# 16x8-head attentions: the next norm's turn behind the scores, its store first on ScalarE, and VectorE's copy of the second quad between two pairs of maxima

**Profile.** The page is one execution under the profiler, slowest core; times in us unless marked ns, Lnnn a source line. Parts: engine busy times, 40 slices in busy tenths (PEclk is TensorE's granted clock), DMA queues, the critical chain, the costliest instruction groups (busy, mean ns, idle before and its releaser), DMA issues. The chain is left out here.

```text
span 2072.8 us, 50134 instructions
## 1 busy us (share of the span) xinstructions
PE 1663.2 (80%) x14781; PEld 1328.5 (64%) x14781; DVE 1333.6 (64%) x4094; ACT 1070.3 (52%) x3602; POOL 907.2 (44%) x1065
## 2 busy tenths in 40 slices
PE   5688468999999984587388887399958888864999
PEld 4455347888888864477266565288845555554888
DVE  3488785666666643013478886677737999857665
ACT  1466115666676751244277775044427777722444
POOL 5488443333333333644366664111169999620000
PEclk9999999999999995799599999599978999976999
DMA  6233010000000001464000000000000000000000
GB/s 250 64 90 91 27 52 4 2 0 0 0 0 0 0 1 40 118 163 136 24 11 9 9 8 5 0 1 0 0 13 17 17 15 15 9 1 3 13 11 14
DMA packets 66449, 63.80 MB, mean 31 GB/s; under 512 B 9920, under 2 KB 51792, under 8 KB 65968
## 3 DMA queue, kind: packets, MB, share of 16 engines
q1 hardware_dynamic: 63344, 56.40, 9.4%
q0 software_dynamic: 3008, 6.19, 0.9%
HBM read 53.28 MB, written 9.27 MB: 30 GB/s over the span
## 5 line engine op out<-in xcount | busy, mean ns | idle before, releaser
L1256 ACT ACTIVATE a_prob<-bank,a_neg_max 128x128 f32<-128x128 f32 x1024 | 292.5, 421 | 35.8 <-DVE a_neg_max L1035 35.4
L875 ACT ACTIVATE a_prob<-bank,a_neg_max 128x128 f32<-128x128 f32 x512 | 180.8, 379 | 126.8 <-DVE a_neg_max L799 126.8
L1171 PE MATMUL bank<-ident,a_prob 128*128 128x128 f32 x1024 | 167.4, 287 | 69.7 <-DVE a_probT L1042 60.6
L1035 DVE TENSOR_REDUCE a_neg_max<-bank 128x4 f32<-128x512 f32 x256 | 163.9, 682 | 69.0 <-PE bank L1161 69.0
L1171 PEld LDWEIGHTS bank<-ident,a_prob 128*128 128x128 f32 x1024 | 112.1, 143 | 119.4 <-ACT a_prob L1256 73.8
L855 POOL TENSOR_TENSOR a_prob<-a_prob,a_rden 128x512 f32<-128x512 f32 x128 | 130.6, 1040 | 127.4 <-DVE a_rden L837 127.3
L1004 POOL TENSOR_TENSOR a_qk_rstd<-a_qk_var,minus_half 128x32 f32<-128x32 f32 x32 | 173.9, 5436 | 18.0 <-DVE a_normed L1074 17.0
L172 POOL TENSOR_TENSOR a_ln_rstd<-a_ln_var,minus_half 128x1 f32<-128x1 f32 x96 | 53.1, 554 | 222.4 <-DVE a_ln_var L167 222.4
L799 DVE TENSOR_REDUCE a_neg_max<-bank 128x4 f32<-128x512 f32 x128 | 82.5, 686 | 102.4 <-PE bank L714 99.1
L1898 DVE TENSOR_TENSOR mlp_act<-bank,mlp_sil 128x512 f32<-128x512 f32 x128 | 88.3, 689 | 80.9 <-ACT mlp_sil L1864 52.0
L1266 ACT ACTIVATE a_probT<-bank 128x512 f32<-128x512 f32 x128 | 82.3, 643 | 104.4 <-PE bank L1171 104.4
(11 more groups left out here) (375 smaller groups left out, 4675.1 us busy)
## 6 DMA issues: line engine op xcount, KB each, us to landing
mlp_w_slot<-in_f_w1b SPq DMA_DIRECT2D x46, 258.0 KB, 2.7
m_mb<-running_max_rows SPq DMA_DIRECT2D x32, 256.0 KB, 3.2
f_w<-in_experts SPq DMA_DIRECT2D x64, 64.0 KB, 1.7
a_cv<-in_ctxT SPq DMA_DIRECT2D x64, 64.0 KB, 1.8
mlp_x_slot<-expert_rows SPq DMA_DIRECT2D x46, 64.5 KB, 2.3
X<-in_x SPq DMA_DIRECT2D x4, 512.0 KB, 5.9
ctxT<-in_ctxT SPq DMA_DIRECT2D x1, 2048.0 KB, 11.4
f_w<-in_f_w SPq DMA_DIRECT2D x1, 2048.0 KB
```

The lines of the kernel that those rows point to most:

```text
L875: ins = nc.scalar.activation(prob[:, h, odd, i * P:(i + 1) * P], R.bank[2 + odd][:, i * P:(i + 1) * P], ACT.Exp, bias=neg_max[:, odd, i:i ...
L1035: V.tensor_reduce(neg_max[:, q, :], sc, AX.X, ALU.max, negate=True).then_inc(s["maxed"], 1)
L1171: mm = T.transpose(R.bank[TURN_BANK][:, i * P:(i + 1) * P], prob[:, d, q, i * P:(i + 1) * P], R.ident[:, :])
L1256: ins = nc.scalar.activation(prob[:, d, q, i * P:(i + 1) * P], R.bank[2 + q][:, i * P:(i + 1) * P], ACT.Exp, bias=neg_max[:, q, i:i + 1])
```

**Starting point.**

| what | value |
|---|---|
| median of three runs | 2076.91 us (2074.51 to 2078.12) |
| the profiled execution: time, span | 2074.55 us, 2072.8 us |
| busy share of the span: TensorE, VectorE, ScalarE, GpSimd | 80%, 64%, 52%, 44% |
| kind 2, 1100 to 1200 us: busy us of TensorE, VectorE, ScalarE, GpSimd | 87.32, 82.39, 75.32, 64.46 |
| kind 3, 1700 to 1800 us: the same | 85.80, 90.64, 76.90, 86.68 |
| granted TensorE clock in both stretches | 1.00 |

**Reference program.**

```python
x = x + _L2_xattn_ref(_layernorm(x), ctx, ...)   # 16 heads of 8
x = x + _L2_ffn_ref(_layernorm(x), ...)
x = x + _L3_xattn_ref(_layernorm(x), ctx, ...)   # the same, q and k normalised per head
...
def _L2_xattn_ref(x, y, Wq, bq, Wk, bk, Wv, bv, Wo, bo):
    Q, K, V = ...                                # (B, 16, 128, 8)
    attn = softmax(einsum('bhxe,bhye->bhxy', Q, K) * scale)
    ctx = einsum('bhxy,bhye->bhxe', attn, V)
    return ctx @ Wo + bo
```

**Modification.** It reorders stages in the loops of kind 2 and kind 3, and nothing else. On TensorE the next norm's turn comes directly behind the scores, ahead of the first part of the values, where it stood behind the turn of quad 1. On ScalarE its store comes ahead of the exponentials of quads 0 and 1. On VectorE the copy of quad 1 comes behind the maxima of quads 0 and 1, with those of quads 2 and 3 behind it. All waits inside the functions stay.

```diff
-   # VectorE, both kinds
-   (row_max(0, 1, 2), S), (copy_prob(1), S + 1), (row_max(3), S), ...
+   (row_max(0, 1), S), (copy_prob(1), S + 1), (row_max(2, 3), S), ...
    # TensorE
-   (scores, S), (values(0), S + 2), (turn_prob(1), S + 1),
-   (turn_norm, NT), (values(1), S + 2), (turn_prob(2), S + 1)] + ...
+   (scores, S), (turn_norm, NT), (values(0), S + 2), (turn_prob(1), S + 1),
+   (values(1), S + 2), (turn_prob(2), S + 1)] + ...
    # ScalarE, both kinds
-   (exp(0, 1), S), (store, NT), (exp(2), S), ...
+   (store, NT), (exp(0, 1), S), (exp(2), S), ...
```

More of the change, by code:

```diff
@@ L1103, in _ @@
                     run_ticks(dve, B, 1, [
-                        (row_max(0, 1, 2), S), (copy_prob(1), S + 1), (row_max(3), S), (evac_v, S + 1),
+                        (row_max(0, 1), S), (copy_prob(1), S + 1), (row_max(2, 3), S), (evac_v, S + 1),
                         (residual, S + 4), (normalise, NT - 1), (copy_prob(3), S + 1), (normalise_heads, S + 2)])
@@ L1107, in _ @@
                     run_ticks(dve, B, 1, [
-                        (of_two(row_max(0, 1, 2)), S), (of_two(copy_prob(1)), S + 1), (of_two(row_max(3)), S),
+                        (of_two(row_max(0, 1)), S), (of_two(copy_prob(1)), S + 1), (of_two(row_max(2, 3)), S),
                         (of_two(evac_v), S + 1), (of_two(normalise), NT - 1), (of_two(residual), S + 4),
@@ L1217, in _ @@
                 run_ticks(pe, B, 1, [
-                    (scores, S), (values(0), S + 2), (turn_prob(1), S + 1),
-                    (turn_norm, NT), (values(1), S + 2), (turn_prob(2), S + 1)] +
+                    (scores, S), (turn_norm, NT), (values(0), S + 2), (turn_prob(1), S + 1),
+                    (values(1), S + 2), (turn_prob(2), S + 1)] +
                     front + [(values(2), S + 2), (turn_prob(3), S + 1), (values(3), S + 2), (project_out, S + 3),
@@ L1279, in _ @@
                     run_ticks(act, B, 1, [
-                        (exp(0, 1), S), (store, NT), (exp(2), S), (copy_prob(2), S + 1), (exp(3), S),
+                        (store, NT), (exp(0, 1), S), (exp(2), S), (copy_prob(2), S + 1), (exp(3), S),
                         (copy_prob(0), S), (evac_q_k, Q)])
@@ L1283, in _ @@
                     run_ticks(act, B, 1, [
-                        (of_two(exp(0, 1)), S), (of_two(store), NT), (of_two(exp(2)), S),
+                        (of_two(store), NT), (of_two(exp(0, 1)), S), (of_two(exp(2)), S),
                         (of_two(copy_prob(2)), S + 1), (of_two(exp(3)), S), (of_two(copy_prob(0)), S),
```

**Effect.** The kernel now needs 0.81% more time.

The changed kernel takes 2091.55 us (median of six runs, 2089.97 to 2094.13) where the kernel before, run beside it, took 2074.47 us. The ratio is 1.0081, with a 95% interval of 1.0068 to 1.0094: 17 us slower. The profiled execution took 2092.47 us with a span of 2090.7 us.

The account below looks back on a forecast made before the run. The prediction took both loops to be bound by a ring of waits, not one full engine: 2077 + 30 (kind 3) + 8 (kind 2) = 2115, taken as 2113 us because some delay may fall into gaps; range 2094 to 2127.

Parts of the forecast that it names:

- The wait itself: TensorE, kind 3: the moved turn waits for ScalarE's evacuation of bank 0, so the values start some 1.24 us late.
- Kind 2, +8 us: Kind 2 loop: exponentials of quad 2 released about 0.3 us later, delaying quad 3's copy and turn; 26 ticks, +8 us.
- Kind 3, +30 us: Kind 3 loop: everything up to the copy of quad 3 comes 1.2 us later each tick; some 25 ticks, +30 us.
- the row of small work: VectorE, kind 3: small stages between the last maximum and the copy of quad 3, on the ring; no size given.
- the ring that the prediction named: Kind 3: VectorE's maxima, copies and small work, then TensorE's turn of quad 0 and scores; a tick of 8.73 us.
- The way to the other side: Early evacuations spare the turn its wait; each tick 0.15 us shorter, about 2069 us; faster by over 0.2% given 0.06.

**Why the prediction was right in its direction and too large.**

The main cause of the measured 17 us: the moved turn of the next norm waits, in each tick, until ScalarE has evacuated the PSUM bank that the turn writes, and all of TensorE's work behind it waits with it (1.05 us of idle time in kind 3, 0.49 in kind 2); so quad 1 is turned and copied late, and the two maxima that the change puts behind that copy pass the delay on to the exponentials of quad 2 and to the copy of quad 3. It takes both parts. With the turn moved alone the kernel took 2074.5 us, with VectorE's new order alone 2075.14, against some 2075 before; with both of them and ScalarE's old order 2094.04. With all three new orders, but the turn in a bank that it need not wait for, it took 2070.68.

The forecast was 2113 us, with a range of 2094 to 2127; 2091.55 was measured, 2.5 us below the range.

**The wait itself: right.** The prediction said that in kind 3 the moved turn waits for ScalarE's last evacuation of the previous tick, and that the values behind it start 1.24 us late. Measured from the start of the scores they start at 2.50 us (1714.19 - 1711.69) where it was 1.07 (1708.47 - 1707.40), so 1.43 late. The signal took longer than assumed: the turn begins 0.3 us after the evacuation, not 0.05.

**Kind 2, +8 us: right in size and path, with one error in between.** The forecast was +0.3 us a tick, because the maximum of quad 2, now behind the copy of quad 1, releases the exponentials of quad 2 later, and the copy of quad 3 hangs on them. The ticks went from 7.95 to 8.31 us, the attention from 239.8 to 247.5 us, +7.7. The path shows in the timeline, first of the kernel before, then of the changed one:
```profile
1165.17 1.89 DVE L1035 TENSOR_REDUCE a_neg_max<-bank 128x4 f32<-128x512 f32 x3 [0.65 <-PE bank L1161]
...
1168.15 1.20 ACT L1256 ACTIVATE a_prob<-bank,a_neg_max 128x128 f32<-128x128 f32 x4
...
1170.59 0.69 DVE L1042 COPY a_probT<-bank 128x512 f32<-128x512 f32 x1 [0.54 <-PE bank L1171]
```
```profile
1167.21 1.29 DVE L1035 TENSOR_REDUCE a_neg_max<-bank 128x4 f32<-128x512 f32 x2 [0.65 <-PE bank L1161]
...
1169.38 0.69 DVE L1042 COPY a_probT<-bank 128x512 f32<-128x512 f32 x1 [0.88 <-PE bank L1171]
...
1170.70 1.14 ACT L1256 ACTIVATE a_prob<-bank,a_neg_max 128x128 f32<-128x128 f32 x4 [0.17 <-DVE a_neg_max L1035]
...
1173.08 0.69 DVE L1042 COPY a_probT<-bank 128x512 f32<-128x512 f32 x1 [0.17 <-PE bank L1171]
```
From the first maximum to the exponentials of quad 2 it is 3.49 us where it was 2.98, and they wait for the maximum; to the copy of quad 3 it is 5.87 where it was 5.42. This tick is one of the long ones: ticks of 8.20 and 8.40 us take turns. The prediction also said that the copy of quad 1 would not come later, since the maximum taken away ahead of it offsets the wait. It does come later, 2.17 us behind the first maximum here and 1.96 in the tick before (1160.98 - 1159.02), where it was 1.81 (1166.98 - 1165.17).

**Kind 3, +30 us: the step that failed.** The prediction said that the copy of quad 1 comes 0.6 us later, that one more maximum of 0.6 stands behind it, and that "everything up to the copy of quad 3 comes 1.2 us later each tick". It took the row of small work between the maxima and the copy of quad 3 as fixed. It is not. From the first maximum to the copy of quad 3 it was 6.25 us (1706.08 - 1699.83) and is 6.92 (1719.77 - 1712.85), 0.67 more. The copy of quad 1 starts 0.89 later behind the first maximum (2.70 against 1.81), the maximum adds 0.60, and normalise, 1.16 us before and 0.34 now, gives 0.82 back: 0.89 + 0.60 - 0.82 = 0.67. The term that was mis-sized is this row of work, put 0.82 us a tick too long; the copy's delay, put 0.3 too short, hides part of that. Averaged over sixteen ticks in the middle of the loop the growth was 0.58 us where 1.2 was forecast: over some 25 ticks that is some 15 us of the 20 between the forecast 30 and the measured 10.4. The rest is the count, as the ticks at both ends of the loop grew less or not at all. No run held normalise long with everything else changed; that the 0.82 us would have been added is worked out from these rows.

**Why normalise gave time back.** In kind 3 of the kernel before, normalise started 0.19 us behind the start of GpSimd's masking of k and ended 0.08 us after that mask. With normalise moved ahead of the mask, in the kernel before and nothing else changed, it took 0.335 us in the median in place of 1.2, and the kernel 2062.95 us. That wait also closed the ring that set kind 3's tick, and it was not the ring that the prediction named, which ran over VectorE and TensorE alone. From GpSimd's root of the variances to the mask 5.40 us (1702.84 - 1697.44), from the mask's start to the end of normalise 1.35, from there to the end of the q and k norm 1.96 (1706.15 - 1704.19), and 0.09 to the next root: 8.80 us, the step from that root to the next at 1706.24. So VectorE had slack that looked like work: the first 0.8 us by which it was pushed cost nothing. This is also why the late turn alone cost next to nothing in kind 3: there the copy of quad 1 started 2.53 us behind the first maximum (1710.64 - 1708.11), 0.72 late, and the tick went from 8.76 to 8.86 us.

The Trainium skill, SBUF — State Buffer, section "SBUF: two separate sides", says that VectorE and GpSimd share one pair of ports as an exclusive lock: a VectorE instruction in a two-port mode blocks while a GpSimd instruction holds the pair. The trace agrees, with 1.16 us for normalise beside the mask and 0.34 us clear of it. The Trainium skill, VectorE: DVE Perf Modes, section "The perf-mode tier table", lists `tensor_scalar` on float32 in SBUF at twice the base rate; its part "Why PSUM operands drop a tier" says that the mode 2×_2P needs both SBUF read ports and that a PSUM operand holds float32 to the base rate. Normalise is of the first sort; the copy of v out of PSUM (L1028) took 0.28 us beside the mask, as that would have it. No run here shows the two rates themselves.

**The way to the other side.** The prediction named evacuations early enough for the turn not to wait, with 0.15 us won a tick and 2069 us. Without the wait for the bank the kernel took 2070.68 us, with 0.16 us won a tick in kind 2, where the store no longer stands between ScalarE's exponentials, and nothing in kind 3, which stood on the ring through GpSimd. That it is the store's place which wins the 0.16 us was not isolated.

**What to carry to other kernels.**

Before a stage is moved forward on one engine, look up what its wait hangs on: here it was the last work of another engine's tick, and moving the stage from 0.3 us behind that (1700.86 against 1700.55 in kind 3) to a place ahead of it turned a wait that was already met when the stage came up into one that everything behind it pays. A delay and a reordering can each be free alone and cost 17 us together, so single parts must be tried both alone and together.

When the durations of one instruction on VectorE lie far apart (333 to 1309 ns for normalise over the whole kernel before), look for a GpSimd instruction whose end the long ones share. Here that time was a wait and not work; it hid slack and a ring, and moving the one instruction ahead of GpSimd's won 12 us.

**What the runs showed that was not expected.**

- The wait for the end of GpSimd's mask is shown as the instruction's own duration: normalise on the same 128 x 128 float32 tile is listed with 334 to 1309 ns in kind 3 of the two kernels, and the row has no idle time before it. VectorE's busy time in 1700 to 1800 us fell from 90.64 us in the kernel before to 76.78 in the changed one. The longer tick alone would make it 90.64 x 8.76 / 9.34 = 85.0; the rest, 8.2 us or 0.77 in each of 10.7 ticks, is about the 0.82 that normalise was shorter.
- VectorE's busy share pointed to it as the engine that bounds kind 3. With the blocked time gone, the tick stopped at 8.16 us, where GpSimd's mask of 1.27 us, three instructions of about 0.5 us and its root of 5.45 us follow one another nearly without a gap.
